# Product layers of a graph network: edge sums kept by feature, the linear maps moved into the product loop, and long row stores

## The chip, the cores and the metric

The kernel runs on one core of one Trainium2 chip. The metric is the device time of one execution, in microseconds (us). Five engines work side by side and wait for each other on semaphores: TensorE (PE; its weight loads are shown as PEld), VectorE (DVE), ScalarE (ACT), GpSimd (POOL) and SyncE (SP, which here only issues DMAs). POOL issues the indirect DMAs (gathers and scatters by index).

## The reference, cut to what matters

Four message-passing layers run over 3125 nodes of 160 features (64 scalars, and 32 vectors of 3 components) and 50000 edges; a layer norm follows each. Layers 0 and 3 are the two product layers that the change rewrites; layers 1 and 2 are filter layers, left alone.

```python
# a product layer (layer 0; layer 3 has other constants)
xj = x[col]; s, v = xj[:, :64], xj[:, 64:].reshape(e, 32, 3)
m0 = s @ Wm_ss * dist / 8 + einsum('eui,ei->eu', v, r_vec) @ Wm_vv * c + s @ Lm_s / 8
m1 = (s @ Wm_sv)[:, :, None] * r_vec[:, None, :] / 8 + einsum('eui,uw->ewi', v, Wm_vs) * dist * c + einsum('eui,uw->ewi', v, Lm_v) * c
a0, a1 = split(segment_sum(concat(m0, m1), row, n))
u0 = einsum('nu,nv,uvw->nw', xs, a0, Wu_ss) + einsum('nui,nvi,uvw->nw', xv, a1, Wu_vv) + xs @ Lu_s
u1 = einsum('nu,nvi,uvw->nwi', xs, a1, Wu_sv) + einsum('nui,nv,uvw->nwi', xv, a0, Wu_vs) + einsum('nui,uw->nwi', xv, Lu_v)
x = layernorm(x + x + concat(u0, u1))      # constants of u0, u1 left out
```

The maps Wm and Lm are linear, so the kernel sums products of gathered rows and edge attributes first and applies the maps once per node.

## The kernel before, in words

**Ordering (to 636 us).** Edges are sorted by source and by destination into groups of 256 edges (two halves of 128, 220 groups), each of which belongs to one tile of 128 nodes; there are 25 tiles. A first block computes the positions by source. A second block, from line 416, runs on four engines at once. POOL scatters the 391 columns of small source records with one indirect DMA each (line 261), and in every 16 of them waits for earlier ones. SP copies the wide edge attributes into rows of 86 words in the DRAM array `rec_lin`: DRAM to DRAM in pieces of 26 columns, 64 words (lines 272 to 275) and then 16 words of each row, and at the end, once VectorE has the destination's positions (`loc_d_ready`, line 452), the last 6 words (line 427). VectorE meanwhile computes the order by destination, its groups and some constants. The block ends when all are through.

**A product layer** (`product_layer`, line 531) has four stages with a barrier between them:

- *Edge loop* (lines 575 to 687). POOL gathers the source rows of each group into one of 16 buffers (line 601, two gathers a group). VectorE builds the one-hot matrix of the group's destination nodes (line 642) and two kinds of products of the row and the edge vector (lines 646, 649); ScalarE multiplies the row by the distance (line 611). TensorE multiplies with the one-hot matrix as weights and the row and messages as moving data, 160 and 448 columns wide (lines 682, 685), and VectorE adds both results to the sums of the tile (lines 660, 661). An f32 matmul is two passes on TensorE, each with its own weight load. Behind its last group ScalarE scales the layer's weights (lines 618 to 634).
- *Maps* (lines 707 to 819). For each of the 25 node tiles ScalarE lays out sums and x (lines 717 to 724), VectorE and POOL split x in three bf16 parts (lines 761, 766, 746 to 753), TensorE transposes all of it (lines 798 to 803), and the maps W0, Wt and W1 and the linear part Lu run (lines 812 to 816); x becomes 2x plus its linear part (line 782).
- *Product loop* (lines 846 to 992). Seven blocks of 448 nodes, each of 27 units: 11 "ss" and 8 "vv" units and 8 units "sv" or "vs". TensorE lays a spread operand in one of two PSUM buffers, VectorE multiplies it with its partner (line 915), TensorE contracts the product two units later (lines 961, 966). ScalarE copies the next block of x (line 885) and the parts kept for a block (lines 877 to 880), for which TensorE lays a spread of x at the end of the block before (lines 922 to 932). In layer 0 POOL scatters the wide rows into the order by destination meanwhile (line 300), 391 indirect DMAs; the block ends when both are through.
- *Back* (lines 997 to 1010). The results are transposed back and added to x.

Each group of the edge loop waits by count on the ones before: products for g+2 are built while g is summed, and the order on VectorE is set by hand.

```python
build(g + 2, ...)                  # line 656: one-hot and products of group g + 2
dve.wait_ge(agg_done, g + 1)       # line 657: TensorE is through with group g
pe.wait_ge(msg_ready, g + 1)       # line 677
wait(pe, evac_done, g - 1)         # line 679: one of two PSUM buffers is free
```

## Time and profile before

| what | value |
|---|---|
| time, median of 3 runs (lowest to highest) | 4824.78 us (4820.41 to 4826.35) |
| profiled execution | 4825.82 us, span 4824.0 us |
| mean granted TensorE clock | 0.951 |
| layer 0: edge loop, maps, product loop, back (start, us) | 636.0, 1232.0, 1332.4, 1837.0 to 1858.8 |
| layer 3: edge loop, maps, product loop, back (start, us) | 3623.0, 4210.3, 4311.6, 4786.2 to 4798.2 |
| DMA packets, those under 512 B | 396799, 279992 |

The profile is of one execution; its time is 1.8 us over its span, and 1.0 us over the median of the runs shown. Stages are read off the first and last instructions of their lines in the timeline. In its rows PEclk is the granted clock of TensorE as a share of full speed: 1.00 is 2.4 GHz and 0.50 is 1.2 GHz.

### The profile page before, as it was taken

What the parts mean: (1) busy time and instruction counts of PE and PEld (TensorE: products, weight loads), DVE (VectorE), ACT (ScalarE), POOL (GpSimd) and SP (SyncE); (2) the same over time, 40 slices, a digit from 0 to 9 for tenths busy, and PEclk for the clock granted to TensorE, in tenths of its full rate; (3) what the DMA queues carried; (4) which work ended last, traced back from release to release, by engine and by line L of the source; (5) the groups of instructions that cost most, each with busy time, mean ns of one, the idle gap of its engine ahead of it and who ended that gap; (6) DMA issues with size and microseconds to landing.
All of it is one profiled execution on the core that took longest, in us unless ns stands there. A gap on an engine that the chain in (4) does not pass through costs nothing. (4 is left out here: it accounts for less than half of the span.)

```text
span 4824.0 us, 70526 instructions
## 1 busy us (share of the span) xinstructions
PE 3716.6 (77%) x15214; PEld 1956.8 (41%) x15214; DVE 3345.8 (69%) x7702; ACT 1877.9 (39%) x6536; POOL 2619.8 (54%) x2715
## 2 busy tenths in 40 slices
PE   0000049888699994999999869999977888779997
PEld 0000024444522223566666734444454444442222
DVE  9600057777577773799999748888866777667877
ACT  0000012222500001788888439999932222330000
POOL 2766777777267772566666136666616777520000
PEclk9999999999999995999999669999968999999999
DMA  8999332223122220233333112233314222300000
GB/s 218 71 40 18 4 70 65 65 65 62 5 72 70 69 70 23 75 75 75 75 75 74 16 40 63 63 63 62 61 15 100 65 65 65 48 1 1 1 0 17
DMA packets 396799, 262.94 MB, mean 55 GB/s; under 512 B 279992, under 2 KB 354738, under 8 KB 396306
## 3 DMA queue, kind: packets, MB, share of 16 engines
q1 hardware_dynamic: 285154, 98.48, 19.7%
q0 software_dynamic: 109504, 162.74, 16.3%
q8 instruction: 44, 0.72, 0.1%
q10 hardware_dynamic: 2032, 0.47, 0.0%
q14 instruction: 65, 0.53, 0.0%
HBM read 213.02 MB, written 64.47 MB: 58 GB/s over the span
## 5 line engine op out<-in xcount | busy, mean ns | idle before, releaser
L1163 POOL DMA_INDIRECT rowb<-h_rows,recb x880 | 897.6, 1020 | 608.2 <-DVE prod L1233 286.1
L611 ACT ACTIVATE aT<-room,recs 128x160 f32<-128x160 f32 x880 | 328.6, 420 | 1472.2 <-DMA room<-in_x,recs 1045.3
L682 PE MATMUL psa<-room,aT 128*128 128x160 f32 x1760 | 340.4, 316 | 727.8 <-DVE aT L649 591.3
L1298 PE MATMUL psa<-msg,oh 128*128 128x320 f32 (+1 forms) x1760 | 737.0, 501 | 1.1 <-DVE acc L1261 0.8
L685 PE MATMUL psb<-aT 128*128 128x448 f32 x1760 | 735.7, 541 | 0.0
L915 DVE TENSOR_TENSOR zb<-bc,aT 128x1344 f32<-128x1344 f32 x378 | 567.2, 1535 | 150.2 <-PE bc L939 86.8
L682 PEld LDWEIGHTS psa<-room,aT 128*128 128x128 f32 x1760 | 257.2, 190 | 1007.6 <-DVE aT L649 923.6
L601 POOL DMA_INDIRECT room<-in_x,recs x440 | 432.2, 982 | 146.5 <-issue 132.8
L601 POOL DMA_INDIRECT room<-h_rows,recs x440 | 424.4, 965 | 156.0 <-issue 132.9
L261 POOL DMA_INDIRECT rec_s<-small_rec_s,pos_s x391 | 387.7, 991 | 150.6 <-issue 150.6
L646 DVE TENSOR_TENSOR aT<-room,recs 128x384 f32<-128x384 f32 x440 | 245.6, 558 | 291.0 <-DMA room<-h_rows,recs 145.9
L300 POOL DMA_INDIRECT rec_d<-stage,pos_d x391 | 374.4, 958 | 131.0 <-issue 118.9
L1187 ACT ACTIVATE msg<-prod,recb 128x160 f32<-128x160 f32 x880 | 376.3, 428 | 109.6 <-DVE prod L1233 90.4
L1294 PE MATMUL psw<-fc,hid 128*128 128x448 f32 (+1 forms) x880 | 390.7, 526 | 2.9 <-ACT hid L1180 2.9
L1189 ACT ACTIVATE msg<-prod,recb 128x96 f32<-128x96 f32 x1320 | 391.7, 359 | 0.0
L685 PEld LDWEIGHTS psb<-aT 128*128 128x128 f32 x1760 | 311.7, 191 | 164.4 <-issue 164.4
L1298 PEld LDWEIGHTS psa<-msg,oh 128*128 128x128 f32 x1760 | 300.6, 190 | 171.5 <-issue 84.0
L1233 DVE TENSOR_TENSOR prod<-psw,rowb 128x192 f32<-128x192 f32 (+1 forms) x1320 | 355.8, 324 | 0.0
L1192 ACT ACTIVATE msg<-prod,recb 128x32 f32<-128x32 f32 x1320 | 321.6, 307 | 0.0
L1300 PE MATMUL psb<-msg,oh 128*128 128x320 f32 x880 | 309.2, 433 | 0.0
L663 DVE MEMSET rawt<- 128x64 f32 x2 | 0.2, 112 | 445.0 <-PEq L107 436.8
L877 ACT COPY xv<-bc 128x1344 f32<-128x1344 f32 x14 | 17.9, 1278 | 731.5 <-PE bc L926 731.5
(279 smaller groups left out, 6311.5 us busy)
## 6 DMA issues: line engine op xcount, KB each, us to landing
rec_d<-empty_d SPq DMA_DIRECT2D x20, 946.0 KB, 18.2
recb<-rec_d SPq DMA_DIRECT2D x220, 86.0 KB, 1.9
stage<-rec_lin SPq DMA_DIRECT2D x32, 516.0 KB
rowb<-h_rows,recb POOLq DMA_INDIRECT x880, 2.8
rec_lin<-in_edge_attr SPq DMA_DIRECT2D x15, 832.0 KB
room<-in_x,recs POOLq DMA_INDIRECT x440, 2.6
room<-h_rows,recs POOLq DMA_INDIRECT x440, 2.6
rec_s<-small_rec_s,pos_s POOLq DMA_INDIRECT x391
```

What stands on the lines that cost most here:

```text
L261: pool.indirect_dma_start(rec_s, bass.IndirectOffsetOnAxis(pos["s"][0:rows, c:c + 1].bitcast(U32), 0), small_rec["s"][0:rows, c, :], None) ...
L300: pool.indirect_dma_start(rec_d, bass.IndirectOffsetOnAxis(pos["d"][0:rows, c:c + 1].bitcast(U32), 0), stage[h][0:rows, k, :], None).then_ ...
L601: pool.indirect_dma_start(rowb[g % DEEP][:, k, :], None, rows, bass.IndirectOffsetOnAxis(recs[:, TPG * g + k, S_IDX:S_IDX + 1].bitcast(U32 ...
L682: nc.tensor.matmul(psa[b][:, 0:C], oh[slot % SLOTS][:, k, :], rowb[slot][:, k, :], start=(k == 0), stop=(k == TPG - 1))
L685: last = nc.tensor.matmul(psb[b][:, 0:A_W - C], oh[slot % SLOTS][:, k, :], msg[slot % SLOTS][:, k, :], start=(k == 0), stop=(k == TPG - 1))
L915: nc.vector.tensor_tensor(z, left, right, ALU.mult).then_inc(paired, 1)
L1163: pool.indirect_dma_start(rowb[slot][:, k, :], None, h_dram, bass.IndirectOffsetOnAxis(recb[slot][:, k, D_IDX:D_IDX + 1].bitcast(U32), 0)) ...
L1187: last = nc.scalar.activation(m[:, k, 0:C], pr[:, k, 0:C], ACT.Copy, scale=rb[:, k, D_E4:D_E4 + 1])
L1189: last = nc.scalar.activation(m[:, k, 352 + 96 * i:448 + 96 * i], pr[:, k, 224 + 2 * NV * i:320 + 2 * NV * i], ACT.Copy, scale=rb[:, k, D_ ...
L1233: return nc.vector.tensor_tensor(dst, w[:, :, wcol:wcol + NV].unsqueeze(2).broadcast_to([P, TPG, m, NV]), x_, ALU.mult)
L1294: nc.tensor.matmul(psw[slot % 2][:, 0:TPG * NW], hid[slot % 2][:], fc2[:], start=True, stop=True).then_inc(fc2_done, 1)
L1298: last = nc.tensor.matmul(psa[b][:, 0:WA], oh[slot % SLOTS][:, k, :], msg[slot % SLOTS][:, k, 0:WA], start=st, stop=en)
```

## The change

Four things change. **Row stores**: SP loads 26 columns of the wide attributes into SBUF, ScalarE copies them and VectorE the last 6 words into whole rows of 86 words, and SP stores these to `rec_lin`, 8944 bytes in a piece for each partition. **Edge sums by feature**: the messages become the weights, in five blocks of 128 features, and the one-hot matrix the moving data, so that sums come out as features by nodes; the row's own copy and its product with the distance stand in the message, made by ScalarE; one add of five blocks takes the place of two. **Split of x**: its three bf16 parts and their transposes are made in the edge loop, one step in a group, 25 tiles over 220 groups. **Maps in the product loop**: the maps stage is gone; units "a1", "a0" and "xv" are laid ahead for the next block (behind units 8, 14 and 20) and copied by ScalarE, Lu runs at the head of a block's contractions, and the add of x moves to the last stage, as 2x plus the result. The two loops over blocks are written out.

```diff
+        def rows_in_order(sc):
+            W = 26
+            def on_sync(sp):
+                def load(i):
+                    wait(sp, attr_placed, i - 1)
...
+                        sp.dma_start(b[i % 2][:], body[:, firsts[i]:firsts[i] + W, :]).then_inc(attr_in[i % 2], 16)
+                for i in range(2):
+                    load(i)
...
+                for i in range(len(firsts)):
+                    sp.wait_ge(attr_placed, i + 1)
+                    sp.wait_ge(small_placed, i + 1)
+                    sp.dma_start(rec_lin[:, firsts[i]:firsts[i] + W, :], rowsb[i % 2][:]).then_inc(stored[i % 2], 16)
+                    if i + 2 < len(firsts):
+                        load(i + 2)
...
+            def on_scalar(act):
+                for i in range(len(firsts)):
+                    act.wait_ge(attr_in[i % 2], 32 * (i // 2 + 1))
+                    wait(act, stored[i % 2], 16 * (i // 2))
+                    nc.scalar.copy(rowsb[i % 2][:, :, D_E64:D_E64 + 64], e64b[i % 2][:])
+                    nc.scalar.copy(rowsb[i % 2][:, :, D_E16:D_E16 + 16], e16b[i % 2][:]).then_inc(attr_placed, 1)
...
-                    for j0 in range(0, JF, 26):
-                        sp.dma_start(rec_lin[:, j0:j0 + 26, D_E4:WD], small_rec["d"][:, j0:j0 + 26, :]).then_inc(linear, 16)
...
                     order_dve(dve)
-                    stand(dve, loc_d_ready)
+                    rows_dve(dve)
                     groups_d(dve)
...
-        A_D, A_RS, A_RV, A_W = C, 2 * C, 2 * C + 3 * NS, 2 * C + 3 * NS + 3 * NV
+        A_S, A_V, A_R, A_W = 0, P, 4 * P, 5 * P
...
-                    acc = sb(sums_scope, f"acc_{n}", [P, NT, A_W])
+                acc = sb(layer, f"acc_{n}", [P, 5, NT * P])
...
+                            def split(slot, turn):
+                                i = x_tile(slot, turn, 0)
...
+                                    nc.scalar.copy(xsp[:, :, 0, :], groups5(one(x[:, ds(i, 1), :]))).then_inc(x_first, 1)
...
+                                nc.scalar.copy(m[:, :, 0:NS], row[:, :, 0:NS])
+                                nc.scalar.copy(i_blocks(m, NS, NS + NV), row[:, :, NS:C].rearrange("p k (i c) -> p k i c", i=3))
+                                for k in range(TPG):
+                                    d = one(recs[:, ds(TPG * g + k, 1), S_E4 + 3:S_E4 + 4])
+                                    nc.scalar.activation(m[:, k, NS:P], row[:, k, 0:NS], ACT.Copy, scale=d)
+                                    last = nc.scalar.activation(i_blocks(m, NS + NV, P)[:, k], row[:, k, NS:C].rearrange("p (i c) -> p i c", i=3), ACT.Copy, scale=d)
+                                last.then_inc(dist_ready, 1)
+                                split(slot, turn)
...
+                                split(slot, turn)
+                                dve.wait_ge(agg_done, g + 1)
+                                wait(dve, evac_done, g)
+                                a = acc[:, :, ds(tile * P, P)]
+                                nc.vector.tensor_tensor(a, psa[slot % 2][:, 0:A_W].rearrange("p (b q) -> p b q", b=5), a, ALU.add).then_inc(evac_done, 1)
...
+                                pe.wait_ge(msg_ready, g + 1)
+                                pe.wait_ge(dist_ready, g + 1)
+                                wait(pe, evac_done, g - 1)
+                                b, m, o = psa[slot % 2], msg[slot % SLOTS], oh[slot % SLOTS]
+                                for q in range(5):
+                                    for k in range(TPG):
+                                        last = nc.tensor.matmul(b[:, q * P:(q + 1) * P], m[:, k, q * P:(q + 1) * P], o[:, k, :],
+                                                                start=(k == 0), stop=(k == TPG - 1), skip_group_check=True)
+                                last.then_inc(agg_done, 1)
...
+                ahead = {8: "a1", 14: "xv", 20: "a0"}
+                units = [(0, kind, ()) for kind in ahead.values()]
+                for b in range(NB):
+                    for u, (kind, cs) in enumerate(own):
+                        units.append((b, kind, cs))
+                        if u in ahead and b + 1 < NB:
+                            units.append((b + 1, ahead[u], ()))
...
+                                act.wait_ge(spread, u + 1)
+                                m, to = {"a1": (3, a1r), "xv": (3, xv4), "a0": (2, xa0)}[kind]
+                                nc.scalar.copy(to[b % 2][:], bc[u % 2][:, 0:m, 0:BLK]).then_inc(kept, 1)
...
+                                if kind == "a1":
+                                    for i in range(3):
+                                        last = nc.tensor.matmul(bank[:, i, 0:BLK], w1[:].rearrange("k r w -> k (r w)"), acc[:, 1 + i, at], start=True, stop=True)
+                                elif kind == "a0":
+                                    nc.tensor.matmul(bank[:, 1, 0:BLK], w0[:].rearrange("k r w -> k (r w)"), acc[:, 0, at], start=True, stop=False)
+                                    nc.tensor.matmul(bank[:, 1, 0:BLK], wt[:].rearrange("k r w -> k (r w)"), acc[:, 4, at], start=False, stop=True)
...
+                            def linear(b):
+                                wait(pe, u_copied, b)
+                                nc.tensor.matmul(ps_s[0:NS, 0:BLK], lu_s[:], xa0[b % 2][:, 0, :], start=True, stop=False, skip_group_check=True)
+                                for i in range(3):
+                                    nc.tensor.matmul(ps_w[NV * i:NV * (i + 1), 0:BLK], lu_v[:], xv4[b % 2][:, i, :], start=True, stop=False, skip_group_check=True)
...
-                                    nc.vector.tensor_tensor(x[:, t_, :], x[:, t_, :], back[t_ % 4][:, 0:C], ALU.add).then_inc(added, 1)
+                                nc.vector.scalar_tensor_tensor(x[:, t_, :], x[:, t_, :], 2.0, back[t_ % 4][:, 0:C], ALU.mult, ALU.add).then_inc(added, 1)
```

## Rows read from the trace of the kernel before

**Rows 1.** The page: busy time, share of the span, instructions.

```profile
PE 3716.6 (77%) x15214; PEld 1956.8 (41%) x15214; DVE 3345.8 (69%) x7702; ACT 1877.9 (39%) x6536; POOL 2619.8 (54%) x2715
```

**Rows 2.** Busy time by stage: window, length, engines, PEclk, DMA share, GB/s.

```profile
91.00:636.00 545.00, 1.05 (x4) 0.93 (x4) 103.57 (x237) 0.00 (x0) 387.87 (x392) 1.00 1.26 34
636.00:1232.00 596.00, 495.36 (x1760) 272.41 (x1760) 436.20 (x1103) 175.75 (x467) 432.15 (x440) 1.00 0.32 67
1232.00:1332.40 100.40, 71.35 (x525) 59.11 (x525) 60.62 (x150) 49.89 (x200) 28.04 (x75) 0.96 0.00 1
1332.40:1837.00 504.60, 462.14 (x2128) 133.04 (x2128) 366.13 (x247) 36.33 (x42) 374.43 (x391) 0.96 0.23 69
1837.00:1858.80 21.80, 21.62 (x100) 21.41 (x100) 7.74 (x25) 0.00 (x0) 0.00 (x0) 0.50 0.00 1
4210.30:4311.60 101.30, 71.98 (x525) 59.34 (x525) 60.63 (x150) 50.04 (x200) 28.05 (x75) 0.95 0.00 1
4311.60:4786.20 474.60, 461.95 (x2128) 133.03 (x2128) 366.00 (x247) 36.33 (x42) 0.00 (x0) 0.99 0.00 0
4786.20:4798.20 12.00, 11.38 (x100) 11.24 (x100) 8.03 (x25) 0.00 (x0) 0.00 (x0) 1.00 0.01 2
```

**Rows 3.** The scatter, line 261; then its timeline: start, length, [idle before].

```profile
L261 POOL DMA_INDIRECT rec_s<-small_rec_s,pos_s x391: 900/958/1941, 91.5 to 628.5; - x196
265.37 0.97 POOL L261 DMA_INDIRECT rec_s<-small_rec_s,pos_s  x1 [18.09 <-issue]
418.90 0.96 POOL L261 DMA_INDIRECT rec_s<-small_rec_s,pos_s  x1 [12.46 <-issue]
561.65 0.96 POOL L261 DMA_INDIRECT rec_s<-small_rec_s,pos_s  x1 [1.68 <-issue]
```

**Rows 4.** The last row copies, line 427; the window of the clearing stores.

```profile
L427 SPq DMA_DIRECT2D rec_lin<-small_rec_d x15: 587/6981/8257, 394.5 to 487.8; - x15
14.00:60.00 46.00, 1.05 (x4) 0.93 (x4) 44.14 (x114) 0.00 (x0) 1.09 (x2) 1.00 0.99 410
```

**Rows 5.** The gather, line 601 in layer 0, and the clearing beside it.

```profile
L601 POOL DMA_INDIRECT room<-in_x,recs x440: 942/946/11277, 642.3 to 1207.2; - x147
639.67 12.72 DVE L666 MEMSET acc<- 128x15200 f32 x1 [3.11 <-issue]
```

**Rows 6.** Timeline of TensorE, one group of the edge loop.

```profile
903.47 0.78 PE L682 MATMUL psa<-room,aT 128*128 128x160 f32 x4 [0.36 <-DVE acc L661]
904.09 1.67 PE L685 MATMUL psb<-aT 128*128 128x448 f32 x4
```

**Rows 7.** Timeline of TensorE in the maps stage.

```profile
1262.12 0.39 PE L815 MATMUL ps_a<-rxT,wt 128*128 128x128 f32 x2
1262.35 0.81 PE L816 MATMUL ps_a<-cT,w 128*128 128x384 f32 x2
```

**Rows 8.** Timeline of VectorE in one group of the edge loop.

```profile
904.23 0.56 DVE L646 TENSOR_TENSOR aT<-room,recs 128x384 f32<-128x384 f32 x1 [0.33 <-DMA room<-in_x,recs]
904.97 0.32 DVE L660 TENSOR_TENSOR acc<-psa,acc 128x160 f32 x1
905.20 0.62 DVE L661 TENSOR_TENSOR acc<-psb,acc 128x448 f32 x1
```

**Rows 9.** ScalarE: a copy of the maps stage; scaled copies by form.

```profile
1232.28 0.35 ACT L720 COPY stg<-acc 128x192 f32<-128x192 f32 x1
L1189 ACT ACTIVATE msg<-prod,recb 128x96 f32<-128x96 f32 x1320 | 391.7, 359 | 0.0
```

**Rows 10.** ScalarE: the last scaling of weights, layer 0, in the timeline.

```profile
1231.23 0.33 ACT L634 ACTIVATE lu<-lu 64x160 f32<-64x160 f32 x1
```

**Rows 11.** Timeline of TensorE as a block starts, product loop, layer 3.

```profile
4522.95 0.65 PE L947 MATMUL bc<-xs,wsv 64*128 64x448 f32 x2 [1.29 <-DVE zb L915]
```

**Rows 12.** The wide scatter, line 300, beside the product loop.

```profile
L300 POOL DMA_INDIRECT rec_d<-stage,pos_d x391: 900/958/1030, 1336.5 to 1828.9; - x196
```

**Rows 13.** The clearing of sums ahead of layer 3, in the timeline.

```profile
3594.60 12.77 POOL L508 MEMSET acc<- 128x15200 f32 x1 [82.64 <-POOLq L107]
```

More of the change, by code:

```diff
@@ L435, in _ @@
                     scatter_pool(pool)
+                @block.scalar
+                def _(act):
+                    rows_act(act)
                 @block.tensor
@@ new lines, in product_layer @@
+                for b in range(NB):
[3 more added lines that the diff above has]
+                            units.append((b + 1, ahead[u], ()))
+                kept_kinds = tuple(ahead.values())
+                n_ops = [0 if kind in kept_kinds else 2 if kind in ("sv", "vs") else 1 for b, kind, cs in units]
+                ops_to = [sum(n_ops[:u]) for u in range(len(units) + 1)]
@@ new lines, in product_layer @@
+                kept_to = [sum(1 for v in units[:u] if v[1] in kept_kinds) for u in range(len(units) + 1)]
+                kept_by = {(b, kind): kept_to[u + 1] for u, (b, kind, cs) in enumerate(units) if kind in kept_kinds}
+                ops_by = {b: max(ops_to[u + 1] for u, v in enumerate(units) if v[0] == b and n_ops[u]) for b in range(NB)}
+                ZS = 5
+                into_s = [(kind, c, i) for kind, cs in own for c in cs if kind in ("ss", "vv") for i in range(3 if kind == "vv" else 1)]
```

735 lines of the change are left out of this document (306 added, 429 removed).

## The prediction

> **What bounds the kernel now.** I began with the page's busy shares [rows 1]: no engine is busy over 77% of the span, so the limit changes from stage to stage, and a table of busy time by stage comes next [rows 2]. Its first row is the row stage, 545.0 us, in which POOL alone works to the end. Next is the edge loop of layer 0, 596.0 us: TensorE is busy for 495.4 and POOL for 432.2. The maps take 100.4 us in layer 0 and 101.3 in layer 3 with no engine busy for three quarters of it: a chain of short steps. In the product loop TensorE is busy for 462 of 474.6 us in layer 3: it is the bound there. In layer 0 the same work [rows 2] stands in 504.6 us, because the wide scatter issues its last column 496.5 us in [rows 12].
>
> Second I asked what paces the two POOL stages. In the row stage the scatter runs from 91.5 to 628.5 us, 391 DMAs [rows 3]; it pauses three times, for 18.09, 12.46 and 1.68 us. The two long pauses fall before SP issues its last row copies, at 487.8 us [rows 4], the short one behind that: I read the long ones as the scatter waiting for DMAs of its own that landed late. In the edge loop the gathers go from 642.3 to 1207.2 us [rows 5]; without the first, which took 11.28 us beside the clearing of the sums, that is 553.6/438 = 1.264 us each, 2.53 us a group. VectorE waits for a gather within each group [rows 8], TensorE for VectorE [rows 6]: POOL paces this loop, all others have slack.
>
> A difference of 0.2% (9.6 us) is about what a measurement of this kernel can tell from no change.
>
> **The row stage.** Thirty column-piece copies from DRAM to DRAM, of 64 and 16 words a row, and 15 stores of 6 words go; 30 loads and 15 stores of long pieces come, on SP's queue, with 30 ScalarE copies and 15 small VectorE copies. ScalarE is idle in this stage [rows 2], so its copies cost nothing while SP's chain ends before POOL's. Data: 128 partitions x 26 rows of 80 words loaded and of 86 stored, 15 times, 33 MB in all; at the 410 GB/s that the clearing stores reached [rows 4] that is 80 us, and it may start when VectorE has the order by destination, well inside the stage. VectorE's groups and constants queue behind its 15 copies, each of which waits for a store; nothing but the block's end waits for them, and the 80 us leave it room. What SP stores is read only two stages on. So the scatter still ends the stage, and only its pauses change. At best each costs 1.68, as the one with no copies about: 32.2 - 5.0 = 27 us gained, and a little pitch (29). At worst the first grows under the long pieces by what the second loses: nothing gained. The second falls behind the new transfers' 80 us, the first beside them: I take 8 us, 1.7 and 1.7 for the three, **-21 us**.
>
> **The edge loops.** POOL's work is the same, so the price is zero while the others stay under 2.53 us a group. TensorE has twenty passes of 128 columns, each with a new 128x128 weight block, for eight of 160 and 448 columns. Two passes of that very shape start 1262.12, the next instruction's first at 1262.35 [rows 7]: 0.115 us each, 2.30 a group. The nearest other row is dearer: four passes of 160 columns took from 903.47 to 904.09 [rows 6], 0.155 each. I take 0.115, the same shape and type, and keep 0.155. With 0.05 for the transposes of x the group costs TensorE 2.35. ScalarE has six operations a group for two; none is over 0.36 us, by the 192-column copy and the scaled 96-column one [rows 9], so at most 2.16, and four short steps for a tile of x every 8.8 groups; below 2.53 too. VectorE's two adds of 160 and 448 columns took 0.32 and 0.62 [rows 8]; one of 640 at the slope between them, 1.04 ns a column, takes 0.82, no more than the two. Its two steps of the split are 0.32 each in 8.8 groups, against 0.33 idle in a group. Steps of the split that wait for each other lie one group apart; ScalarE's next messages wait behind such a wait, and 16 gather buffers cover it.
>
> What does show: the sums have 5 x 3200 = 16000 columns instead of 15200, so clearing them goes from 12.72 to 13.4 us, and the first gather waits for it [rows 5]: +0.7; the same on POOL ahead of layer 3 [rows 13]: +0.7. ScalarE's last group is longer, and the weight scaling behind it closes the loop [rows 10]: +0.9 in each layer (0 to 1.4). Together **+3**.
>
> The Trainium skill, "TensorE: Matmul & The Clock Gate", section on the back-to-back issue gap, has streams of load and matmul pairs at N = 128 sustained at 81 ns a matmul, against 56 for the matmul alone. Estimated from it, a pass here would take 1.45 times its streaming time, some 0.15 us; the sum by that is the first rival's. The row of 0.115 us speaks against it.
>
> **The maps stage** goes whole: -100.4 and -101.3 [rows 2], **-201.7**. Its cover is not needed: what it did for x is in the edge loop, and the maps come next.
>
> **The product loops.** A 448-column f32 pass costs 0.42 us at most (four in 1.67) and 0.35 by the slope between 160 and 448 columns [rows 6]; I take 0.38. Ahead of each of six blocks stand "a1" (six passes) and "a0" (four): 6 x 10 x 0.38 = 22.8. Lu is two passes and, for three column strips side by side, two more: 7 x 4 x 0.38 = 10.6. The spread of x stood there before. At each start of a block TensorE waited 1.29 us for VectorE [rows 11]; as units now follow on without a break I take 0.9 of it back, six times: -5.4. Before the first unit come ten such passes: 3.8 us, or twice that at half the clock, since TensorE has stood still behind ScalarE's scaling; ScalarE's copy of a block of x goes: +4.6. Layer 3: **+32.6** (with 0.42 and no stall saved +43; with 0.35, +28).
>
> Layer 0: the same work makes 474.6 + 32.6 = 507.2 us. The scatter starts with the stage as before and ends it no earlier than 504.6: +2.6. But then TensorE works up to the end. Before, it was through some 30 us earlier, and the last stage ran at PEclk 0.50 and took 21.8 us; in layer 3, at 1.00, the same 100 matmuls took 12.0 [rows 2]: -9.8. Together **-7.2** (0 if TensorE is through well before the scatter). The 2x in the last add changes no shape: zero.
>
> **Sum**: -21 + 3 - 201.7 + 32.6 - 7.2 = -194. The profiled execution took 4825.8, its span 4824.0; 4825.8 - 194 = 4632. It lies 1.0 us over the median: **4631 us**.
>
> **Rivals.** *First, TensorE becomes the bound of both edge loops*, since a weight load is not hidden behind so short a pass. A load there was busy for 272.41/1760 = 0.155 us [rows 2], and 160-column passes came at that distance [rows 6]. Then a group takes 20 x 0.155 + 0.05 = 3.15, and 440 groups cost 0.62 more each: +273, **4904 us**, slower. It bites from 0.124 us a pass and outweighs the whole gain from 0.146. Against it: the rows of the same shape. Chance 4%; a pace between the two points, say 0.13, gives 4631 + 53 = 4684: 10%.
>
> *Second, the row stage gains nothing*: the scatter's small writes queue behind long pieces in the same DMA engines, and its first pause is as long as all three together now: **4652 us**. For it: the copies of before did just that; against it: far fewer pieces, and 80 us of work where row copies were issued until 487.8 us [rows 4]. The Trainium skill, "DMA: Bandwidth & Descriptors", section on queues and rings, has each engine drain a whole packet, about 9 to 17 descriptors, from one queue before it turns to the next; with 8944-byte pieces that is this rival's mechanism. No row here shows it. Chance 17%.
>
> *Third, the units laid ahead stall the pipeline*, as VectorE gets nothing from them: 1.29 us [rows 11] for each of 18 in a layer: +46, **4677 us**, 7%. TensorE has its own two contractions to do meanwhile, which speaks against it.
>
> **How the numbers follow.** My forecast has 62%, with its own range 4605 to 4660 by the bounds above. The second and third rivals and most of the middle case of the first lie below 4690; better terms throughout give 4600. So 4600 to 4690 holds eight in ten. Slower: the first rival, 4%; within 0.2%: a pace near 0.145, 2%; faster: 94%.
>
> **What would show it.** No stretch of some 100 us between edge and product loop; gathers at 2.53 us a group and passes 0.11 to 0.12 us apart, TensorE waiting once a group; the scatter's first pause under 18 us and the stage near 524 us; product loop of layer 3 near 507 us; the last stage of layer 0 at PEclk 1.00 in 12 us. A TensorE without waits in the edge loop, or POOL waiting for it, would make me wrong.

## The result, and the profile after the change

The changed kernel takes 4622.71 us (median of four runs, 4617.57 to 4635.70) against 4822.59 for the kernel before in the same series (4816.25 to 4826.35): a ratio of 0.9603 [0.9566, 0.9639], 200 us less. The forecast was 4631 us. The profiled execution of the changed kernel took 4635.7 us, its span 4633.9: the slowest of the four, 13 us above their median. One stage, the last of layer 3, explains 9 of the 13, and the last two experiments are about it.

First the page and the table of stages; they answer [rows 1, 2]. The columns after the length are busy us of PE, PEld, DVE, ACT and POOL, then PEclk, DMA share and GB/s.

```profile
PE 3708.5 (80%) x19946; PEld 2338.8 (50%) x19946; DVE 3250.2 (70%) x7083; ACT 2204.4 (48%) x8112; POOL 2566.7 (55%) x2565
```

```profile
90.00:612.00 522.00, 1.05 (x4) 0.93 (x4) 106.78 (x251) 30.33 (x30) 387.92 (x391) 1.00 0.19 66
612.00:1210.60 598.60, 523.64 (x4525) 508.48 (x4525) 447.15 (x938) 379.39 (x1446) 433.87 (x440) 0.99 0.32 67
1210.60:1718.60 508.00, 501.48 (x2254) 147.77 (x2254) 366.51 (x245) 30.79 (x35) 374.40 (x391) 1.00 0.24 68
1718.60:1731.00 12.40, 11.38 (x100) 11.24 (x100) 8.02 (x25) 0.06 (x1) 0.00 (x0) 1.00 0.01 1
4079.30:4587.50 508.20, 502.27 (x2254) 147.94 (x2254) 366.52 (x245) 30.65 (x35) 0.00 (x0) 0.99 0.00 1
4587.50:4608.50 21.00, 19.76 (x100) 19.55 (x100) 8.02 (x25) 0.29 (x1) 0.00 (x0) 0.56 0.00 1
```

The stretches that no engine fills, 1232.0 to 1332.4 and 4210.3 to 4311.6 in the kernel before, have no counterpart. In the product loop of layer 3 TensorE is busy for 502.3 of 508.2 us, where it was for 462.0 of 474.6: it is the bound in both, with 40.3 us more work and 6.7 less idle time. And the last line is new: the last stage of layer 3 ran at a mean PEclk of 0.56 and took 21.0 us, where before it ran at 1.00.

Profile against profile, stage by stage (the layer 3 edge loop from its first gather to the first pass of the next stage):

| part | forecast | us before, us after | difference |
|---|---|---|---|
| row stage | -21 | 545.0, 522.0 | -23.0 |
| edge loop of layer 0 | +3, both together | 596.0, 598.6 | +2.6 |
| edge loop of layer 3 | | 580.8, 580.9 | +0.1 |
| maps, layers 0 and 3 | -201.7 | 201.7, none | -201.7 |
| product loop, layer 3 | +32.6 | 474.6, 508.2 | +33.6 |
| product loop, layer 0 | +2.6 | 504.6, 508.0 | +3.4 |
| last stage, layer 0 | -9.8 | 21.8, 12.4 | -9.4 |
| last stage, layer 3 | 0 | 12.0, 21.0 | +9.0 |
| from layer 0 to the first gather of layer 3 | 0 | 1770.7, 1767.4 | -3.3 |
| what lies before the row stage and behind the last stage | 0 | 116.8, 115.4 | -1.4 |
| sum | -194 | 4824.0, 4633.9 | -190.1 |

**The row stage.** The scatter and the ends of its three pauses, in the timeline of POOL (start, length, [idle before]); they answer [rows 3]. Below them, from the page, the wide scatter of layer 0 with its idle time.

```profile
L261 POOL DMA_INDIRECT rec_s<-small_rec_s,pos_s x391: 905/958/1776, 90.2 to 605.0; - x196
...
250.43 0.97 POOL L261 DMA_INDIRECT rec_s<-small_rec_s,pos_s  x1 [6.41 <-issue]
...
395.35 0.96 POOL L261 DMA_INDIRECT rec_s<-small_rec_s,pos_s  x1 [1.69 <-issue]
...
538.09 0.96 POOL L261 DMA_INDIRECT rec_s<-small_rec_s,pos_s  x1 [1.68 <-issue]
...
L334 POOL DMA_INDIRECT rec_d<-stage,pos_d x391 | 374.4, 958 | 147.1 <-issue 118.9
```

The pauses add up to 9.8 us instead of 32.2. The row stores run from 181.4 to 262 us: the first pause falls within them, the others behind them. The wide scatter does not pause: 118.9 us in the 390 gaps between its DMAs, 0.30 each.

**The edge loops.** All gathers of layer 0 (shortest, median and longest ns, first and last start), then its timeline: how it starts, stretches of TensorE, and how it ends. They answer [rows 5 to 8].

```profile
L646 POOL DMA_INDIRECT rowb<-in_x,recs x440: 942/946/12181, 619.2 to 1185.8; - x147
...
616.85 13.39 DVE L747 MEMSET acc<- 128x16000 f32 x1 [3.28 <-issue]
...
619.19 12.18 POOL L646 DMA_INDIRECT rowb<-in_x,recs  x1 [13.29 <-DMA recs<-rec_s]
631.67 0.96 POOL L646 DMA_INDIRECT rowb<-in_x,recs  x1 [0.30 <-issue]
...
709.67 4.70 PE L764 MATMUL psa<-oh,msg 128*128 128x128 f32 x40 [1.07 <-ACT msg L679]
...
737.37 11.90 PE L764 MATMUL psa<-oh,msg 128*128 128x128 f32 x100
...
902.83 5.86 PE L764 MATMUL psa<-oh,msg 128*128 128x128 f32 x51
...
905.26 0.82 DVE L739 TENSOR_TENSOR acc<-psa,acc 128x640 f32 x1 [0.51 <-PE psa L764]
...
1196.46 2.47 PE L764 MATMUL psa<-oh,msg 128*128 128x128 f32 x20 [0.88 <-ACT msg L679]
1199.50 2.47 PE L764 MATMUL psa<-oh,msg 128*128 128x128 f32 x20 [0.57 <-ACT msg L679]
```

51 passes in a row take 5.86 us, of which the last is 0.28: 0.1117 us from pass to pass, each with a new weight block. Twenty are 2.23 us, under POOL's 2.53. In the last eleven groups one comes every 3.0 to 3.6 us, with TensorE waiting for messages of rows that land late. The kernel before has this too: its stage ends 24.8 us behind the start of its last gather [rows 5], as here.

**The start of the product loop** of layer 3, timeline of TensorE, beside [rows 11]:

```profile
4079.36 4.82 PE L875 MATMUL bc<-acc,w 128*128 128x448 f32 x6 [8.81 <-PEq L620]
...
4085.60 0.96 PE L877 MATMUL bc<-acc,w 128*128 128x448 f32 x2
4086.40 0.92 PE L878 MATMUL bc<-acc,wt 128*128 128x448 f32 x2
...
4088.78 1.30 PE L887 MATMUL bc<-xpT,sel 96*128 96x448 bf16 x6 [1.09 <-ACT xa L841]
...
4092.11 0.96 PE L901 MATMUL ps_s<-xa,lu_s 128*64 128x448 f32 x2
4093.01 0.95 PE L903 MATMUL ps_w<-xv,lu_v 128*32 128x448 f32 x6
```

The first six passes come 0.75 us apart, behind 8.8 us in which TensorE stood still; L878's two stand 0.375 apart. The two passes of Lu and the two for its three strips take 1.78 us, from 4092.11 to 4093.89.

### The profile page after: what moved, and what is told of

Its sections match the earlier page's. It is cut to its first block and busy times, and to the rows that moved or that the text cites. A ratio compares the mean times of both kernels' runs of the same rounds, so it can differ in the third digit from the quotient of the medians.

```text
span 4633.9 us, 79659 instructions
## 1 busy us (share of the span) xinstructions
PE 3708.5 (80%) x19946; PEld 2338.8 (50%) x19946; DVE 3250.2 (70%) x7083; ACT 2204.4 (48%) x8112; POOL 2566.7 (55%) x2565
## 5 line engine op out<-in xcount | busy, mean ns | idle before, releaser
L764 PE MATMUL psa<-oh,msg 128*128 128x128 f32 x8800 | 1040.3, 278 | 651.4 <-ACT msg L679 608.6
L764 PEld LDWEIGHTS psa<-oh,msg 128*128 128x128 f32 x8800 | 1004.5, 193 | 680.2 <-issue 642.2
L646 POOL DMA_INDIRECT rowb<-in_x,recs x440 | 433.9, 986 | 147.0 <-issue 128.2
L646 POOL DMA_INDIRECT rowb<-h_rows,recs x440 | 423.2, 962 | 155.4 <-issue 126.7
L334 POOL DMA_INDIRECT rec_d<-stage,pos_d x391 | 374.4, 958 | 147.1 <-issue 118.9
L866 DVE TENSOR_TENSOR zb<-bc,a1r 128x1344 f32<-128x1344 f32 x224 | 340.6, 1552 | 114.4 <-PE bc L890 68.1
L714 DVE TENSOR_TENSOR msg<-rowb,recs 128x384 f32<-128x384 f32 x440 | 245.2, 557 | 237.9 <-DMA rowb<-in_x,recs 119.8
L739 DVE TENSOR_TENSOR acc<-psa,acc 128x640 f32 x440 | 359.8, 818 | 24.3 <-PE psa L764 22.5
L866 DVE TENSOR_TENSOR zb<-bc,xa 128x1344 f32<-128x1344 f32 (+1 forms) x154 | 231.6, 1512 | 157.2 <-PE bc L887 154.5
L679 ACT ACTIVATE msg<-rowb,recs 128x96 f32<-128x96 f32 x880 | 316.7, 360 | 0.0
L678 ACT ACTIVATE msg<-rowb,recs 128x64 f32<-128x64 f32 x880 | 298.3, 339 | 0.0
```

Source lines behind the costliest of these rows:

```text
L334: pool.indirect_dma_start(rec_d, bass.IndirectOffsetOnAxis(pos["d"][0:rows, c:c + 1].bitcast(U32), 0), stage[h][0:rows, k, :], None).then_ ...
L646: pool.indirect_dma_start(rowb[g % DEEP][:, k, :], None, rows, bass.IndirectOffsetOnAxis(recs[:, TPG * g + k, S_IDX:S_IDX + 1].bitcast(U32 ...
L739: nc.vector.tensor_tensor(a, psa[slot % 2][:, 0:A_W].rearrange("p (b q) -> p b q", b=5), a, ALU.add).then_inc(evac_done, 1)
L764: last = nc.tensor.matmul(b[:, q * P:(q + 1) * P], m[:, k, q * P:(q + 1) * P], o[:, k, :], start=(k == 0), stop=(k == TPG - 1), skip_group ...
L866: nc.vector.tensor_tensor(zb[d % ZS][:, 0:m, :], left, right, ALU.mult).then_inc(paired, 1)
```

## The experiments

Where an experiment is read by its stages, those of the first profile of the changed kernel are set beside it.

**1. The row part alone**, in the kernel before, and nothing else of the change:

```diff
-        def lay_out_rows(sp, linear):
...
+        def rows_in_order(sc):
...
-                    n = lay_out_rows(sp, linear)
...
+                    rows_sp(sp)
...
+                    rows_dve(dve)
```

> The kernel before with the row part of the change alone. The changed kernel's scatter pauses for 6.4, 1.7 and 1.7 us where before it paused for 18.1, 12.5 and 1.7. My theory: these 22 us are the work of the row part and of nothing else, since only the size and number of the copies beside the scatter differ: about 4800 us, 22 below the kernel before (0.9954 of it), with pauses of 6 to 8, 1.7 and 1.7 us. Rival: the pauses follow the moment at which the scatter starts (it starts 1.3 us earlier in the changed kernel) or vary from run to run: within 5 us of the kernel before.

Measured: 4800.51 us (ten runs) against 4822.45, ratio 0.9958 [0.9942, 0.9974], 22 us. The pauses are 5.6, 1.7 and 1.7 us. The row part does what it does in the changed kernel, and by itself.

**2 and 3. More work for TensorE in the edge loops.**

```diff
-                                for q in range(5):
+                                for q in tuple(range(1)) + tuple(range(5)):
                                     for k in range(TPG):
...
```

and with range(3) in the second. The texts miscount: an f32 matmul is recorded as two passes, so a repeated block adds four passes a group and not two. The profiles show 10560 and 14080 passes in 440 groups: the runs had 24 and 32 passes where their texts say 22 and 26.

> The changed kernel with 22 passes of TensorE in a group of the edge loops instead of 20: the first block of the sums is formed twice, and the second forming overwrites the first. My theory: POOL paces at 2.53 us a group and TensorE needs 22 x 0.112 = 2.46 and some 0.05 for the transposes, so the two passes stand in its slack: 0 to 10 us slower than the changed kernel, 4620 to 4635 us. Rival: TensorE, which the trace shows waiting for ScalarE's messages, has no slack that counts, and each pass shows: 2 x 0.112 x 440 = 98 us, about 4720 us.

> The changed kernel with 26 passes of TensorE in a group: the first three blocks of the sums are formed twice. My theory: the group takes 26 x 0.112 + 0.05 = 2.95 us, TensorE becomes the bound and the two edge loops lose (2.95 - 2.53) x 440 = 180 us: about 4800 us, with POOL waiting for the sums and passes still 0.112 us apart. Rival, a weight load that can't be hidden once TensorE has no pause to catch up in: passes at 0.155 us, 4.08 us a group and 4623 + 680 = 5300 us.

Measured: 4669.09 us (24 passes) and 5066.77 us (32). With the right counts and 0.112 us a pass, my theory gives a group of 2.74 and 3.63 us and losses of 92 and 484 us; the rival of the first text gives 197, that of the second over 1000. By the whole time the losses are 46 and 444 us. By the stages, which leave out what the filter layers did in these runs (experiment 9), the two edge loops lost 62 and 452. Between the two runs nothing differs but eight passes in each of 440 groups: 397.7 us by the whole time and 390 by the edge loops, 0.113 or 0.111 us a pass.

What the theory has right is the group: 2.73 and 3.62 us, from TensorE's first pass to its last. It is too high by some 30 us in both runs, most of it at the end of the loop: in the changed kernel the last groups are slower than 2.53 us (experiment 7), and behind them TensorE stands still for 8.8 us while ScalarE scales weights, where it now waits 2.5 and 1.3. The gathers of layer 0 and the first passes behind the loop, with 24 passes, then the timelines of TensorE and POOL with 32:

```profile
L646 POOL DMA_INDIRECT rowb<-in_x,recs x440: 942/949/12066, 619.6 to 1210.8; - x147
...
1240.34 2.12 PE L875 MATMUL bc<-acc,w 128*128 128x448 f32 x5 [2.46 <-PEq L620]
```

```profile
902.81 8.43 PE L764 MATMUL psa<-oh,msg 128*128 128x128 f32 x74
...
906.26 0.96 POOL L646 DMA_INDIRECT rowb<-in_x,recs  x1 [1.10 <-PE psa L764]
907.52 1.22 POOL L646 DMA_INDIRECT rowb<-in_x,recs  x1 [0.30 <-issue]
```

With 32 passes POOL waits for TensorE once a group, and 74 passes follow each other without a break at the same 0.112 us. The weight loads stay hidden even where TensorE has no pause at all. So the cover was real but thin: twenty passes had 0.3 us of 2.53 to spare, and four more passes already show. With 24 the loss is not in POOL's waits for TensorE (6.4 us in layer 0): 174 of the 440 gathers took over 1 us, 41 in the changed kernel, and TensorE ended 26 us behind the last one instead of 15.

**4. The units laid ahead, together.**

```diff
-                ahead = {8: "a1", 14: "xv", 20: "a0"}
+                ahead = {24: "a1", 25: "xv", 26: "a0"}
```

> The changed kernel with the three units that are laid ahead standing together behind the last unit of a block, instead of apart within it. My theory: apart, they cost TensorE their passes alone, because it has contractions of other units to do meanwhile; together they give VectorE nothing for three units, and the next block's first unit waits for ScalarE's copies as in the first block, where TensorE stood still for 1.1 us twice: 2 to 4 us in each of six blocks, 12 to 24 us in layer 3 and as much in layer 0, 4645 to 4670 us. Rival: the units stall the pipeline wherever they stand, or nowhere: within 5 us of the changed kernel.

Measured: 4636.03 us, ratio 0.9609 [0.9580, 0.9638]: by the whole time not to be told from the changed kernel. By the stages: layer 0 from the loop's first pass to the last stage 512.5 us against 508.2, layer 3 512.7 against 508.7. That is 4 us a layer, 0.7 in each of six blocks, where I had expected 2 to 4. The trace shows the wait that I meant, in every block instead of in the first alone, but once and not twice:

```profile
4164.40 0.55 PE L880 MATMUL bc<-xpT,spread_s 96*128 96x448 bf16 x2
4166.03 0.73 PE L887 MATMUL bc<-xpT,sel 96*128 96x448 bf16 x3 [1.09 <-ACT xa L841]
```

VectorE's three empty turns cost nothing beside it: it is busy for 367 of 512 us and catches up. So where these units stand matters little, and the rival was nearer than I was.

**5. The rows held back** until the first pause is over.

```diff
+                sp.wait_ge(scattered, 16 * 64)
                 for i in range(len(firsts)):
                     sp.wait_ge(attr_placed, i + 1)
...
-                    rows_dve(dve)
                     groups_d(dve)
...
+                    rows_dve(dve)
```

> The changed kernel with its row stores held back until the scatter has sent 112 columns, and VectorE's group ends and constants put ahead of the small copies. My theory: the first pause of the scatter, 6.4 us in the changed kernel, is long because the row pieces (181 to 262 us) move beside it; they will then run from about 252 to 335 us, between the first pause and the second (395 us), so all three pauses take 1.7 us: 4.7 us less, about 4618 us. Rival: the first pause is long for another reason, such as the clearing stores that came before it or the first turn of the queue itself: it stays at 5.5 to 6.5 us, and no time changes.

Measured in the timeline of POOL and by the issues of the row stores:

```profile
248.62 0.97 POOL L260 DMA_INDIRECT rec_s<-small_rec_s,pos_s  x1 [1.69 <-issue]
...
L293 SPq DMA_DIRECT2D rec_lin<-rowsb x15: 326/327/1114, 246.8 to 327.5; - x15
```

All three pauses take 1.69 us, and the scatter 511.2 us instead of 515.7. So the row pieces beside it are what makes the first pause longer than the others. The whole took 4633.35 us, ratio 0.9624 [0.9607, 0.9641]: 4.5 us don't show in it.

**6. The scaling of weights ahead of the edge loop.** ScalarE's 26 scalings move with their wait for the loads:

```diff
-                            act.wait_ge(recs_in, 16)
-                            steps(act, NG, DEEP, body)
                             act.wait_ge(w_in, 16 * 16)
...
                             nc.scalar.mul(lu_v[:], lu_v[:], scales["lu_v"]).then_inc(w_scaled, 1)
+                            act.wait_ge(recs_in, 16)
+                            steps(act, NG, DEEP, body)
```

> The changed kernel with ScalarE's scaling of the weights ahead of its edge loop instead of behind it. It takes 11.2 us behind the last messages, 8 of them after TensorE's last pass, and TensorE then begins the product loop at half the clock. My theory: all of this lies on the path, and at the loop's start ScalarE is idle anyway until the first rows land (635.6 us, 16 us after the records), with 16 buffers to cover what is left: 7 us a layer, and 3 more for a product loop that starts warm, 20 us in all, about 4603 us. Rival: the weights land late at the start, the 11 us delay the first messages, and what is gained at the end is lost there; or TensorE starts cold anyway: at most 8 us.

Measured: 4615.52 us, ratio 0.9576 [0.9556, 0.9597]. By stages the rival was right. From the first gather to the product loop layer 0 takes 589.7 us instead of 591.6 and layer 3 579.9 instead of 580.9; the first product comes 7.9 us behind the loop's start instead of 9.6 and 10.2. That is 7 us in all. The timeline of ScalarE, and the gathers of layer 0 (shortest, median and longest ns, first and last start):

```profile
636.22 0.26 ACT L685 ACTIVATE w<-raw 64x64 f32<-64x64 f32 x1 [373.40 <-DMA raw_vs<-in_L_gnn_Wu_vs]
...
647.34 0.28 ACT L674 COPY msg<-rowb 128x128 f32<-128x128 f32 x1
...
L646 POOL DMA_INDIRECT rowb<-in_x,recs x440: 942/947/12121, 620.4 to 1193.8; - x147
```

The weights land at 636 us, and the messages begin 26.9 us behind the first gather, where it was 16.5 in the changed kernel. POOL never waits for a buffer because of it, yet its 440 gathers span 574.4 us instead of 567.6: 66 of them take over 1 us, 41 in the changed kernel, while the engines behind it catch up. That VectorE's denser work does this, as its clearing does in experiment 8, was not tried.

**7. Empty records that read different rows.**

```diff
+                    nc.gpsimd.iota(empty_s[:, :, S_IDX:S_IDX + 1].bitcast(I32).rearrange("p t o -> p (t o)"), [[0, T]], base=0, channel_multiplier=24)
                     nc.gpsimd.memset(empty_s[:, :, S_LOC:S_LOC + 1], -1.0).then_inc(empties, 1)
```

> The changed kernel with the index of an empty record of the first order set to 24 times its partition instead of 0 (an empty record matches no column, so the sums stay as they are). From group 209 of 220 on the records are all empty, and there the rows land later and later in layers 0 and 3: TensorE lags 7 us behind POOL up to group 204 and 15 us at the end. My theory: all 128 descriptors of such a gather read the same row of DRAM, which serves them one after another; from different rows they land as all others do, and each of the two edge loops ends 8 us earlier: 16 us, about 4607 us. Rival: the lag at the end is that of the last buffers or of the weights' loads, and stays: 4623 us.

Measured: 4610.81 us, ratio 0.9564 [0.9542, 0.9585]. By stages the gain is larger than I expected: 578.0 us instead of 591.6 in layer 0, 568.3 instead of 580.9 in layer 3. TensorE in the last 25 us of the loop, to be set against the two groups at 1196 and 1199 us above:

```profile
1173.75 10.19 PE L765 MATMUL psa<-oh,msg 128*128 128x128 f32 x82
1184.19 4.74 PE L765 MATMUL psa<-oh,msg 128*128 128x128 f32 x40 [0.25 <-ACT msg L680]
```

It ends 5.8 us behind POOL's last gather instead of 15.2, which is 9.4 of the 13.6 us; the rest is in the gathers themselves, of which 12 took over 1 us, 41 in the changed kernel. Gathers whose 128 descriptors name one row land slowly; nothing else was changed.

**8. The sums cleared by ScalarE.**

```diff
-                                nc.vector.memset(acc[:], 0.0).then_inc(acc_zero, 1)
...
+                            for q in range(5):
+                                nc.scalar.copy(acc[:, q, :].rearrange("p (t q) -> p t q", t=NT),
+                                               zero[:].unsqueeze(1).broadcast_to([P, NT, P])).then_inc(acc_zero, 1)
```

and no clearing in the layer norm ahead of layer 3.

> The changed kernel with the sums cleared by ScalarE (five copies from a block of zeros at the start of the edge loop) instead of by VectorE in layer 0 and by POOL in the layer norm ahead of layer 3. The page of the changed kernel shows the first gather of layer 0 taking 12.2 us beside VectorE's clearing of 13.4, and in the layer norm an addition on VectorE of 25 columns taking 5.7 us, 0.18 in the other layer norms, until POOL's clearing ends. My theory: it is the clearing that holds the other engine back, at the port that VectorE and POOL share, and ScalarE's copies (about 15 us, idle there) hold nobody: 11 us less in layer 0 and 5.5 in layer 3, about 4606 us, with a first gather of 1 us. Rival: the first gather is long because it is the first, whatever stands beside it: only the 5.5 us of the layer norm, about 4617 us.

Measured: 4609.07 us, ratio 0.9580 [0.9561, 0.9598]. The clearing and the addition in the layer norm in the changed kernel, then in this run the addition, the first gather (12.18 us in the changed kernel) and the first message of layer 3:

```profile
3463.35 13.43 POOL L540 MEMSET acc<- 128x16000 f32 x1 [82.45 <-POOLq L107]
...
3471.08 5.74 DVE L529 TENSOR_SCALAR rstd<-mv 128x25 f32<-128x25 f32 x1
```

```profile
3456.66 0.18 DVE L529 TENSOR_SCALAR rstd<-mv 128x25 f32<-128x25 f32 x1
...
620.48 1.04 POOL L647 DMA_INDIRECT rowb<-in_x,recs  x1 [13.38 <-DMA recs<-rec_s]
...
3487.26 0.30 ACT L675 COPY msg<-rowb 128x128 f32<-128x128 f32 x1 [0.61 <-DMA rowb<-h_rows,recs]
```

10.0 us less in layer 0, 5.6 in the layer norm, and 2.5 lost in the edge loop of layer 3. ScalarE is not late there, as it is through with clearing 0.6 us before the first row lands; half of the 2.5 lies within what that loop does by itself (582.1 us in experiment 9 instead of 580.9), and the rest was not taken apart. My theory held: an instruction of the one engine stood still while the other cleared, until 630.2 and 3476.8 us. The Trainium skill, "SBUF — State Buffer", section "Who interferes with whom", has VectorE and GpSimd share one pair of ports under an exclusive lock, held for a whole instruction; the addition that waits for POOL's clearing agrees with it. By the same section of the Trainium skill a VectorE instruction with at most one input in SBUF does not contend unless it runs in a mode that uses both pairs of ports. Which mode a clearing runs in no run here shows; it held the gather for 12.18 us, which took 1.04 without it, and that measurement decides.

**9, 10 and 11. The changed kernel again; the scalings dealt out in the loop; four edits at once.** In 10 the body of ScalarE's loop does two to four small scalings or one large one behind its messages, in groups 4 to 15. In 11 that stands together with the edits of 5, 7 and 8.

```diff
                                 last.then_inc(dist_ready, 1)
                                 split(slot, turn)
+                                scale_some(g)
```

> The changed kernel once more, unchanged, beside the two runs that go with it. The stages timed in the profiles so far are the same from run to run to within 1 us, but for a few short stages that took 8 us more in some profiles, with TensorE at half the clock (the last stage of layer 3: 19.3 us in the first profile of the changed kernel, 11.1 in four of the kernels made from it). If that is the whole of the spread: 4615 to 4637 us, the last stage of layer 3 at 11.1 or 19.3 us, all pauses of the scatter, edge loops and product loops within 1 us of the first profile. Otherwise a stage of hundreds of us differs by more.

> The changed kernel with the 26 scalings of weights dealt out behind the messages of groups 4 to 15 of the edge loop, instead of standing behind the last group (or ahead of the first, as in the earlier run, where the weights landed only at 636 us and the lag that this gave ScalarE made the gathers 6.8 us longer in layer 0). My theory: ScalarE has 0.8 us to spare in a group, so it is never more than a few us late, the gathers keep their 567.6 us, and the end of the loop is some 8 us shorter with a warm start worth 2 more: 10 us a layer, 20 in all, about 4603 us. Rival: any work that ScalarE does inside the loop comes back as longer gathers: no more than the 7 us that the earlier run's stages gained, about 4616 us.

> The changed kernel with four things at once: rows held back (4.5 us by the stage in its own run), empty records that read different rows (13.6 us in layer 0, 12.6 in layer 3), clearing by ScalarE (10 us in layer 0, 5.6 in the layer norm, 2.5 lost in the edge loop of layer 3), and the scalings dealt out over groups 4 to 15 (8 to 10 us in each layer, by theory). If they add, 4.5 + 26 + 13 + 18 = 62 us less than the changed kernel, about 4560 us. If the clearing leaves ScalarE so late that the scalings make the gathers longer, the last two give back up to 15: about 4575 us.

Measured: 4634.73 us for the changed kernel (4626.80 to 4636.09, ratio 0.9623 [0.9610, 0.9636]), 4612.55 for the scalings (0.9574 [0.9556, 0.9593]) and 4576.72 for the four edits (0.9503 [0.9484, 0.9521]). In 9 the edge loops took 592.8 and 582.1 us, 1.2 more than in the first profile, the product loop of layer 0 2.0 more, and the filter layers between 5.7 less: stages do not repeat within the 1 us that I had set. In 10 the gathers kept 567.9 us, the edge loops ended 7.5 and 8.0 us sooner and the products began 7.9 us into the stage: dealt out in small pieces, this work inside the loop cost nothing that shows. The four edits add to 58 us against experiment 9, by theory 62.

The last stages are one part of the spread from run to run. In 9 the one of layer 3 again took 20 us, in 11 both did:

```profile
4587.20:4607.40 20.20, 19.63 (x100) 19.42 (x100) 8.03 (x25) 0.00 (x0) 0.00 (x0) 0.56 0.00 1
```

```profile
1685.50:1706.20 20.70, 19.68 (x100) 19.47 (x100) 8.02 (x25) 0.14 (x1) 0.00 (x0) 0.56 0.00 1
4536.50:4557.80 21.30, 20.40 (x100) 20.19 (x100) 8.03 (x25) 0.07 (x1) 0.00 (x0) 0.54 0.00 1
```

The filter layers, which the edits but those of 8 leave alone, are another. From TensorE's last pass in layer 0 to the first gather of layer 3 the profiles of the changed kernel and of experiments 2 to 7, 9 and 10 took 1753.0 to 1769.1 us, the longer with TensorE at the lower mean clock; the shortest (experiment 2) and the longest (experiment 7):

```profile
1758.40:3511.40 1753.00, 1609.37 (x6180) 983.38 (x6180) 1414.83 (x4168) 1349.91 (x5116) 924.28 (x884) 0.92 0.27 60
```

```profile
1719.40:3488.50 1769.10, 1628.38 (x6180) 995.67 (x6180) 1415.10 (x4168) 1350.12 (x5116) 924.66 (x884) 0.90 0.27 59
```

A difference of 16 us or less between the profiles of two versions is therefore read by their stages here, and not by the whole.

**12. The four edits, and no pause ahead of the last stage.**

```diff
                                     contract(u - 2)
+                            for i in range(2):
+                                nc.tensor.matmul(bc[0][:, i, 0:BLK], wt[:].rearrange("k r w -> k (r w)"), acc[:, 4, 0:BLK], start=True, stop=True)
```

> The kernel with the four edits, and two more matmuls of TensorE (four passes of 448 columns, 1.5 us, into a bank that nobody reads any more) behind the last contraction of each product loop. In the profiles of the changed kernel and of ten made from it, the last stage of a product layer took 11.1 us with TensorE at 2.4 GHz in 13 of 22 cases and 19 to 20 us at 1.2 GHz in 9, always after the same 1.30 us in which TensorE stands still while ScalarE copies the sums out. My theory: it is this pause that lets the clock fall, or not, by where it comes; with the pause filled, both stages take 11.1 us, at a cost of 0.5 us a layer, and the slowest runs go: about 4566 us (11 less than the profile-like runs of the four edits, which had both stages cold), with a spread under 15 us. Rival: the clock falls for what TensorE does within the stage, 128-column work with waits: cold stages come as often as before, about 4577 us.

Measured: 4566.52 us, 4565.24 to 4570.21 in five runs, ratio 0.9476 [0.9461, 0.9492] to the kernel before: 256 us under its 4822.50 in the same series, and the fastest of all versions. The step into the last stage in the changed kernel, with the passes at which the clock falls, and here, with the windows of both last stages:

```profile
4588.10 0.41 PE L949 MATMUL back<-eye,acc 128*128 128x64 f32 x2 [1.30 <-PEq L815]
...
4589.68 0.41 PE L950 MATMUL back<-ident,acc 96*128 96x96 f32 x2
...
4590.12 0.67 PE L950 MATMUL back<-ident,acc 96*128 96x96 f32 x2
```

```profile
1683.80 1.77 PE L954 MATMUL bc<-acc,wt 128*128 128x448 f32 x4
1685.87 0.41 PE L965 MATMUL back<-eye,acc 128*128 128x64 f32 x2 [0.30 <-PEq L829]
```

```profile
1685.50:1697.90 12.40, 11.45 (x101) 11.24 (x100) 8.03 (x25) 0.00 (x0) 0.00 (x0) 1.00 0.00 1
4527.00:4539.30 12.30, 11.38 (x100) 11.24 (x100) 8.03 (x25) 0.00 (x0) 0.00 (x0) 1.00 0.01 1
```

With the pause cut from 1.30 to 0.30 us both stages ran at 1.00 in the profile. The five runs lie within 5 us, less than the 8 to 9 that one last stage at half the clock costs, so the other four will have had none either: ten stages in ten at full clock, where behind 1.30 us it was 13 of 22. The rival can't explain that by itself, as what TensorE does within the stage is unchanged. But the clock does not fall in the pause: it falls in the stage, 2.0 us behind its first pass in the rows above and 1 to 2.5 us behind it in all nine cases, and then stays down to the stage's end. Not shown is whether the missing pause or the 1.8 us of matmuls in its place keeps it up. And not all of the spread was this: the five runs of the four edits spread over 24 us, of which two last stages can be 17 or 18. They ran on another chip, but there the kernel before spread over 23 us and here over 21.

## Why the prediction was right, point by point

- **Maps stage, -201.7**: the stage is gone, and nothing of it came back in the edge loops. The cover that I named for the split of x, the slack of the edge loop, held: layer 3's loop grew by 0.1 us.
- **Row stage, -21**: -23.0, and experiment 1 gives 22 for this part alone. The pauses that I took at 8, 1.7 and 1.7 us were 6.4, 1.7 and 1.7. That copies beside the scatter lengthen its pauses is shown by experiment 5, where the long pause goes as the pieces move. What it waits for is open: I read it as DMAs of its own that landed late, but the kernel's own waits come ahead of every sixteenth DMA, the pauses one DMA behind every seventh of these waits, and the wide scatter with as many DMAs has none. The second rival, that nothing is gained, is out. The rule on queues that stood with it (the Trainium skill, "DMA: Bandwidth & Descriptors", section "Queues, rings and completion order") can neither be confirmed nor refuted here: no run shows what a DMA engine takes in which order.
- **Edge loops, +3**: +2.7, by its terms in part luck. POOL paces at 2.53 us a group as forecast (438 gathers from 631.7 to 1185.8 us). In layer 0 the first gather grew with the clearing from 11.28 to 12.18 us, +0.9 for +0.7; it began 0.9 us later in its stage, the other gathers gave +0.8, and the end behind the last gather, where +0.9 was forecast, is 24.8 us in both. In layer 3 the end is 1.5 us longer and the gathers are 1.3 shorter. The longer clearing ahead of layer 3 held VectorE's addition for 5.74 us instead of 5.18, and that lies in the stretch before this loop.
- **A sign that did not come.** TensorE was to wait once a group, and a TensorE without waits was to prove me wrong. In the 194 groups between 660 and 1150 us it waited 56 times and took up to 100 passes in a row, which fits ScalarE standing still for up to 3.4 us behind steps of the split, with late messages worked off afterwards. The pace was POOL's all the same: it never waited for TensorE longer than the 0.30 us that lie between any two gathers.
- **The pass of 0.115 us**, the choice on which all hung: 0.1117, and 0.113 as the price of further ones. Taking the row of the same shape [rows 7] and not the nearest by place [rows 6] was right. The first rival and its middle case are out in the changed kernel, but the warning in them was sound: in the edge loops 24 passes cost 62 us, 32 cost 452. The sum by the figure of the Trainium skill ("TensorE: Matmul & The Clock Gate", section "Back-to-back issue gap"), 0.15 us a pass by estimate, is refuted for these f32 passes by 74 of them in a row at 0.112.
- **Product loop of layer 3, +32.6**: +33.6. Term by term: ten passes at 0.375 to 0.40 instead of 0.38 (24 for 22.8); Lu 1.78 a block, 12.5 for 10.6; idle time at VectorE's products 7.9 us before and 3.5 after, -4.4 for -5.4; the first product 10.2 us after the start instead of 6.7, +3.5 for +4.6, which was a choice: the prediction gives no length for the copy that it took off. The terms add to 35.6; small misses of both signs cancel. The bounds beside this sum, +43 and +28, are not what its terms give: they add to +42 with 0.42 and no stall saved, and to +30 with 0.35. The third rival is out, with 3.5 us of waits for VectorE's products in the whole loop; experiment 4 shows a form of it, 0.7 us a block with all three units together.
- **Layer 0, -7.2**: -6.0. TensorE works up to the end of the loop, and the last stage ran at 1.00 in 12.4 us, as forecast.
- **What the sum did not hold.** I took it that a stage entered straight from work runs at full clock. The profiles correct that: behind a pause of 1.30 us the clock falls within the stage in some executions and not in others, in layer 3 as in layer 0, worth 8 to 9 us each, and in experiment 12, without the pause, it did not. It explains the profiled run's +9.0 in a stage for which I had forecast nothing. The nine runs of the changed kernel have their median at 4633.9 us, the first four at 4622.7, on either side of 4631: how near the forecast comes within such a spread is luck.

## What to carry to other kernels

When work is moved under another engine's pace, price the covered engine by rows of the very shape that it will run, then say how much cover is left: here 0.3 of 2.53 us, and a fifth more passes showed at once. Look for stages that no engine fills before tuning full ones; the 200 us here were two such stages, with TensorE the busiest at 71 of 100 us. And when runs of one kernel differ by steps, look for a short stage at half the clock: with two throwaway matmuls in a 1.3 us pause both last stages ran at full clock.

## What the runs showed of the hardware that was not expected

- The clock of TensorE fell to 1.2 GHz in a stage of small passes behind a pause of only 1.30 us, in some executions: with that same pause the last stage took 11.1 us in 13 of 22 cases and 19 to 20 in 9, and in these the fall came 1 to 2.5 us into the stage. With 0.30 us and matmuls in the pause it was 11.1 in both stages of the one profile taken. Why the same pause does it only sometimes was not settled.
- An indirect gather whose 128 descriptors all read one row of DRAM lands late: the empty records, eleven whole groups at the end of an edge loop and the ends of others, cost some 13 us in each product layer.
- The small scatter pauses three times whatever goes on beside it, behind 113, 225 and 337 of its DMAs, 112 apart, and never for under 1.68 us; the wide scatter of 391 DMAs and the gathers do not. What it waits for there is open.
- A late start can be dearer than the delay: with ScalarE 10.5 us late, POOL's gathers of layer 0 took 6.8 us more while the others caught up, though POOL never waited for a buffer. In the profiles the gathers of layer 0 that took over 1 us were 12 (experiment 7), 41 (the changed kernel), 66 (experiment 6) and 174 (24 passes). What lengthens them is open.
